# One VectorE order for another: maxima split early, routing masks made late, in an attention and mixture-of-experts block

## The chip, the cores and the metric

The kernel runs on one core of one Trainium2 chip. Its time is the device time of one execution in microseconds (us), median over runs. TensorE multiplies matrices into PSUM, VectorE and ScalarE work on rows in PSUM and SBUF, GpSimd works on SBUF and issues indirect DMAs, SyncE issues most other DMAs. The engines run their own queues in order and wait for each other by semaphores.

## What is computed

```
x = x + tanh(g_xattn) * attention(layernorm(x), ctx, ctx)      # x: 32 batches of 128 rows x 512
x = x + tanh(g_ffn)   * moe(layernorm(x))
attention: 32 query heads of 16, 8 key/value heads; softmax over 128 positions
moe:   logits = tanh(x Wg1^T) Wg2^T                            # 8 experts
       the 2 largest logits choose experts; softmax of the two weighs them
       expert: silu(x Wup^T + bup) Wdown^T + bdown             # 512 -> 256 -> 512
```

## The kernel before

Phase 1 goes over the 32 batches in a software pipeline of 39 steps (`pipeline`, lines 66 to 74): step s works on eight batches at once, each at another stage. `b0` = s is loaded and gets its row statistics, `b1` is normalised, `b2` gets its scores and row maxima, `b3` its transposed scores, `b4` the weighted sum, `b5` the residual and second normalisation, `b6` the routing logits, `b7` the places of its rows in the experts' lists. Steps 0 to 11 and 28 to 38 are written out; steps 12 to 27 are a loop with four steps to a pass. Phase 2 then runs the experts over 78 tiles of 128 rows, and the results are gathered and mixed. The order of work on each engine is the order in which `step` of that engine is written.

What the change and the prediction speak of, by line:

- L985 and L1008, TensorE: scores(0) to scores(3), four groups of score matmuls into the one tile `s_ps`, each with matmuls of the transposed scores between. A group may overwrite `s_ps` when the maxima of the group before are done.
- L770, VectorE: maxima(0) to maxima(3), the row maxima of those four groups, into `nmax`.
- L778 and L780, VectorE: the split of a batch's maxima into a bf16 part `hi` and the rest `lo` (`nm_parts`). L1032, TensorE, transposes them (behind L1025, the first routing matmul); a matmul with them (L1016) later subtracts the maxima.
- L844, L854, L859, L861 and L787, VectorE: the indices of the two largest logits, their cast to float (`idxf`), the two masks `m1`, `m2` over the 8 experts, and the sum `m12` of the masks. L1039 and L1040, TensorE, the rank matmuls, count rows per expert with `m12`; L1044 (routing logits), L964 (weighted_sum) and scores(2) stand behind them.
- L655 and L663, VectorE: reciprocal of the softmax sum, and "attend", the normalised attention output. L461, GpSimd, then adds the residual into `x_res`; L800 takes its statistics on VectorE.
- L849 and L856, VectorE: statistics and aggregate of a new batch. L476 and L478, GpSimd, make the inverse deviation of it, and L455, GpSimd, behind them, the rest `w_lo` of a chunk of the experts' weights. L795, VectorE, normalises with it.
- L470, GpSimd: the indirect DMAs that scatter rows to the experts' lists.
- L693 to L738, VectorE: routing tables, three pieces behind each step from step 30 on.

Of the kernel before, what the change touches and what calls it, by code (L numbers as in the profile page):

```python
# [19 lines left out]
ALU = mybir.AluOpType  # L20
# [5 lines left out]
KV, G, HD = 8, 4, 16  # L26
H = KV * G
E, HE = 8, 256
# [26 lines left out]
def valid(b, n=B):  # L55

    return not isinstance(b, int) or 0 <= b < n


def wait(eng, sem, value):  # L60

    if not isinstance(value, int) or value > 0:
        eng.wait_ge(sem, value)
# [34 lines left out]
def block_kernel(nc, x_d, ctx_d, gx_d, gf_d, wg1_d, wg2_d, w_d, bup_d, bdn_d, out_d):  # L98
# [5 lines left out]
    with top:  # L104
        def sb(name, shape, dt, stack=top):
            return stack.enter_context(nc.sbuf_tensor(name, shape, dt))

        def sem(name):
            return top.enter_context(nc.semaphore(name))
# [10 lines left out]
        e_diff = sb("e_diff", [P, E * E], F32)  # L120
# [43 lines left out]
        nmax = [sb(f"nmax{i}", [P, H], F32, p1) for i in range(2)]  # L164
        nm_parts = sb("nm_parts", [P, D], BF16, p1)
# [23 lines left out]
        idx8 = sb("idx8", [P, E], U32, p1)  # L189
        idxf = sb("idxf", [P, 2], F32, p1)  # L190
        m1 = [sb(f"m1_{i}", [P, E], F32, p1) for i in range(2)]
        m2 = [sb(f"m2_{i}", [P, E], F32, p1) for i in range(2)]
# [56 lines left out]
        s_done, max_done = sem("s_done"), sem("max_done")  # L249
        nm_hi, nm_lo, nmt_done, nmt_copied = sem("nm_hi"), sem("nm_lo"), sem("nmt_done"), sem("nmt_copied")  # L250
# [8 lines left out]
        top_done, idx_done, idxf_done, masks_done, m12_done, gap_done = (  # L259
            sem(n) for n in ("top_done", "idx_done", "idxf_done", "masks_done", "m12_done", "gap_done"))  # L260
# [31 lines left out]
        def ring2(b, p, per=16):  # L292

            return (b - p) * (per // 2) + per

        def ring4(b, q, per):

            return (b - q) * (per // 4) + per
# [341 lines left out]
        def _(dve):  # L640
            v = nc.vector
# [9 lines left out]
            def weights_sum(b, grp):  # L651

                o = bank_b[:, :].rearrange("p (g k c) -> p g k c", g=G, c=32)
                dve.wait_ge(on_done, 2 * b + grp + 1)
                v.reciprocal(rden[:, :].rearrange("p (g k) -> p g k", g=G), o[:, :, :, HD]).then_inc(rden_done, 1)  # L655

            def attend(b, q, grp):

                o = bank_b[:, :].rearrange("p (g k c) -> p g k c", g=G, c=32)
                dve.wait_ge(rden_done, 2 * b + grp + 1)  # L660
                if grp == 0:
                    wait(dve, scattered[q], ring4(b - RING, q, 32))
                v.tensor_tensor(  # L663
                    z[q][:, :].rearrange("p (k g d) -> p g k d", g=G, d=HD)[:, :, 4 * grp:4 * grp + 4, :],
                    o[:, :, :, 0:HD],
                    rden[:, :].rearrange("p (g k) -> p g k", g=G).unsqueeze(3).to_broadcast([P, G, 4, HD]),
                    ALU.mult).then_inc(att_done, 1)
# [86 lines left out]
            def step(s, u):  # L754
                b0, p0_ = s - O_LOAD, (u - O_LOAD) % 2
                b1, p1_ = s - O_NORM, (u - O_NORM) % 2
                b2, p2_ = s - O_S, (u - O_S) % 2
                b3, p3_ = s - O_ST, (u - O_ST) % 2
                b4, q4 = s - O_OUT, (u - O_OUT) % RING
                b5, p5_, q5 = s - O_GATE, (u - O_GATE) % 2, (u - O_GATE) % RING  # L760
                b6, p6_ = s - O_ROUTE, (u - O_ROUTE) % 2
                b7, p7_, q7 = s - O_SLOT, (u - O_SLOT) % 2, (u - O_SLOT) % RING

                def maxima(j):

                    half, i = j // 2, j % 2
                    dve.wait_ge(s_done, 4 * b2 + j + 1)
                    out = (nmax[p2_][:, :].rearrange("s (g k) -> s g k", g=G)[:, 2 * i:2 * i + 2, 4 * half:4 * half + 4]
                           .rearrange("s g (r c) -> s r g c", r=2))
                    v.tensor_reduce(out, s_ps[:, :].rearrange("s (r g c t) -> s r g c t", r=2, g=2, c=2),  # L770
                                    X_AXIS, ALU.max, negate=True).then_inc(max_done, 1)

                if valid(b3):
                    hi, lo = (nm_parts[:, :].rearrange("s (n c) -> s n c", c=HD)[:, :, j:j + 1] for j in range(2))
                    src = nmax[p3_][:, :].unsqueeze(2)
                    dve.wait_ge(max_done, 4 * b3 + 4)
                    wait(dve, nmt_done, b3)
                    v.tensor_copy(hi, src).then_inc(nm_hi, 1)  # L778
                    dve.wait_ge(nm_hi, b3 + 1)
                    v.tensor_tensor(lo, src, hi, ALU.subtract).then_inc(nm_lo, 1)  # L780
                if valid(b2):
                    maxima(0)
                if valid(b5):
                    weights_sum(b5, 1)
                if valid(b7):
                    dve.wait_ge(masks_done, 2 * b7 + 2)
                    v.tensor_tensor(m12[p7_][:, :], m1[p7_][:, :], m2[p7_][:, :], ALU.add).then_inc(m12_done, 1)  # L787
                if valid(b5):
                    attend(b5, q5, 1)
                if valid(b2):  # L790
                    maxima(1)
                if valid(b1):
# [51 lines left out]
                    v.max_index(idx8[:, :], top8[:, :], lg_sb[p6_][:, :]).then_inc(idx_done, 1)  # L844
                if valid(b2):
                    maxima(3)
                if valid(b0):
                    dve.wait_ge(x_loaded[p0_], ring2(b0, p0_))
                    v.bn_stats(st_n[:, :], x_in[p0_][:, :]).then_inc(n_stats, 1)  # L849
                if valid(b0):  # L850
                    dve.wait_ge(n_stats, b0 + 1)
                if valid(b6):
                    dve.wait_ge(idx_done, b6 + 1)
                    v.tensor_copy(idxf[:, :], idx8[:, 0:2]).then_inc(idxf_done, 1)  # L854
                if valid(b0):
                    v.bn_aggr(mv_n[:, :], st_n[:, :]).then_inc(n_mv, 1)  # L856
                if valid(b6):
                    dve.wait_ge(idxf_done, b6 + 1)
                    v.tensor_scalar(m1[p6_][:, :], e_diff[:, 0:E], idxf[:, 0:1], None,  # L859
                                    ALU.is_equal).then_inc(masks_done, 1)  # L860
                    v.tensor_scalar(m2[p6_][:, :], e_diff[:, 0:E], idxf[:, 1:2], None,  # L861
                                    ALU.is_equal).then_inc(masks_done, 1)
                if isinstance(s, int) and s >= TAB0:
                    for n in range(3 * (s - TAB0), min(3 * (s - TAB0) + 3, 15)):
                        tables(0, n)

            pipeline(dve, step, STEPS, LOOP0, NA + O_SLOT, RING)
            dve.wait_ge(run_done, B)
            dve.wait_ge(w_lo_done, B)
# [300 lines left out]
```

## Time and profile before

| what | before |
|---|---|
| median of 3 runs | 760.76 us (760.4 to 761.66) |
| span of the profiled execution, first to last instruction | 759.1 us |
| TensorE busy | 662.6 us, 87% |
| VectorE busy | 555.8 us, 73% |
| ScalarE busy | 383.8 us, 51% |
| GpSimd busy | 295.9 us, 39% |
| chain that ended last: TensorE, VectorE | 69%, 13% |

The profiled execution is one single execution; its span lies 1.7 us under the median of the runs, which also hold what lies around the span. Phase 1 ends near 421 us. Busy shares are averages over phases; for this change the steps of phase 1 have to be read one by one. In the timelines a row gives the start, the duration, the engine, the line, the operation, the written and the read tiles, and the idle time in front of it with its releaser.

### The profile page before, as it was taken

The numbers are of one execution on the slowest core, as the hardware profiler recorded it, in microseconds if no ns is written. First come the engines' busy times: TensorE is split into PE (matmuls) and PEld (weight loads), VectorE is DVE, ScalarE is ACT, GpSimd is POOL, SyncE is SP. The second block draws the span as 40 slices with busy tenths as digits, with TensorE's granted clock in tenths as the row PEclk, the third lists the DMA queues.
The fourth block names the chain that finished last, engine by engine and source line by source line (L and its number), as shares of the span: only waits on it lengthen the run. The fifth ranks groups of instructions, "written<-read, shape, count | busy, mean of one in ns | idle before, by whom it ended". The sixth has DMA issues, their size and how long they took to land.

```text
span 759.1 us, 17887 instructions
## 1 busy us (share of the span) xinstructions
PE 662.6 (87%) x5232; PEld 456.0 (60%) x5232; DVE 555.8 (73%) x1541; ACT 383.8 (51%) x706; POOL 295.9 (39%) x406
## 2 busy tenths in 40 slices
PE   3789999999999999998897799999999999798500
PEld 1445555555555555554543698889998998686400
DVE  3478888888888888888874467767666678687534
ACT  2267777777677777776653233333333334444300
POOL 4133555555564555554435200000000036677574
PEclk9999999999999999999998699999999999999955
DMA  4622444444344443443223844444455477999897
GB/s 148 229 79 87 138 152 146 132 151 149 133 141 137 149 136 132 154 147 115 98 85 131 305 159 142 152 149 146 156 178 182 154 236 238 356 355 341 283 375 244
DMA packets 67847, 135.15 MB, mean 178 GB/s; under 512 B 8640, under 2 KB 12736, under 8 KB 67520
## 3 DMA queue, kind: packets, MB, share of 16 engines
q1 hardware_dynamic: 46432, 81.28, 32.0%
q0 software_dynamic: 10240, 33.56, 12.6%
q10 hardware_dynamic: 11104, 19.42, 8.3%
q8 instruction: 37, 0.61, 0.3%
q14 instruction: 34, 0.28, 0.1%
HBM read 76.04 MB, written 58.20 MB: 177 GB/s over the span
## 4 chain that ended last, share of the span: by engine, by line
PE 69%; DVE 13%; DMA 7%; issue 5%; POOL 4%; ACT 1%; DVEq 0%; POOLq 0%; SPq 0%; ACTq 0%
PE s_ps L985 12%; PE bank_a L964 8%; DVE nmax L770 7%; PE st_ps L1008 7%; PE st_ps L1118 4%; PE st_ps L1119 4%; PE st_ps L1120 4%; PE s_ps L1102 4%; POOL y_late L514 3%; PE bank_b L973 3%; PE st_ps L1016 3%; DMA out<-r_in 2%; PE bank_c L1025 2%; PE bank_b L1131 2%; PE bank_q L1068 2%
## 5 line engine op out<-in xcount | busy, mean ns | idle before, releaser
L770 DVE TENSOR_REDUCE nmax<-s_ps 128x8 f32<-128x1024 f32 x128 | 156.5, 1222 | 62.6 <-PE s_ps L985 61.3
L985 PE MATMUL s_ps<-k_t,q_t 32*128 32x256 f32 x1024 | 151.8, 415 | 18.8 <-DVE nmax L770 15.1
L545 ACT ACTIVATE probs<-st_ps 128x1024 f32<-128x1024 f32 x128 | 131.1, 1024 | 69.2 <-PE st_ps L1016 65.7
L1008 PE MATMUL st_ps<-q_t,k_t 32*128 32x512 f32 x512 | 145.5, 644 | 0.3
L985 PEld LDWEIGHTS s_ps<-k_t,q_t 32*128 32x128 f32 x1024 | 92.2, 192 | 71.0 <-DVE nmax L770 49.5
L493 POOL DMA_INDIRECT y<-expert_out,rows_all x42 | 42.2, 1005 | 193.1 <-DMA expert_out<-y_sb 183.3
L1118 PE MATMUL st_ps<-w_hi,zh 128*128 x312 | 95.2, 305 | 0.7 <-DVE zl L891 0.7
L1119 PE MATMUL st_ps<-w_lo,zh 128*128 x312 | 88.3, 283 | 0.0
L1120 PE MATMUL st_ps<-w_hi,zl 128*128 x312 | 88.1, 283 | 0.0
L629 ACT ACTIVATE t_sb<-u_sb 128x256 f32<-128x256 f32 x78 | 32.6, 418 | 90.4 <-DVE u_sb L899 90.4
L470 POOL DMA_INDIRECT slots<-z,slot_i x64 | 64.3, 1005 | 16.4 <-issue 16.0
L964 PE MATMUL bank_a<-probs,v_aug 128*32 128x512 f32 x512 | 68.2, 605 | 0.0
L1118 PEld LDWEIGHTS st_ps<-w_hi,zh 128*128 128x128 f32 x312 | 59.9, 192 | 1.1 <-issue 1.1
L1119 PEld LDWEIGHTS st_ps<-w_lo,zh 128*128 128x128 f32 x312 | 60.1, 193 | 0.0
L1120 PEld LDWEIGHTS st_ps<-w_hi,zl 128*128 128x128 f32 x312 | 59.7, 191 | 0.0
L891 DVE TENSOR_TENSOR zl<-s_ps,zh 128x512 fp32r<-128x512 f32 x78 | 53.9, 691 | 7.0 <-ACT zh L616 2.6
L461 POOL TENSOR_TENSOR x_res<-x_res,z 128x512 f32<-128x512 f32 x32 | 40.5, 1266 | 25.0 <-DVE z L663 25.0
L1016 PE MATMUL st_ps<-nm_t,pick 32*128 32x512 bf16 x256 | 49.1, 376 | 0.0
L1102 PE MATMUL s_ps<-ident_f,z_s 128*128 128x128 f32 x312 | 48.1, 279 | 1.0 <-DVEq L870 0.9
L616 ACT ACTIVATE zh<-s_ps 128x512 fp32r<-128x512 f32 x78 | 46.3, 593 | 1.7 <-PE s_ps L1102 1.7
L552 ACT ACTIVATE o_sb<-bank_a 128x512 f32<-128x512 f32 x64 | 38.6, 602 | 16.1 <-PE bank_a L964 16.1
L1102 PEld LDWEIGHTS s_ps<-ident_f,z_s 128*128 128x128 f32 x312 | 39.3, 144 | 12.1 <-issue 1.3
(149 smaller groups left out, 1407.1 us busy)
## 6 DMA issues: line engine op xcount, KB each, us to landing
expert_out<-y_sb SPq DMA_DIRECT2D x78, 256.0 KB, 2.7
z_s<-slots ACTq DMA_DIRECT2D x74, 256.0 KB, 2.7
x_in<-in_x SPq DMA_DIRECT2D x32, 256.0 KB, 2.7
wst<-in_w SPq DMA_DIRECT2D x32, 256.0 KB, 2.6
x_res<-in_x SPq DMA_DIRECT2D x32, 256.0 KB, 2.8
x_scratch<-x_res SPq DMA_DIRECT2D x32, 256.0 KB, 2.0
r_in<-x_scratch SPq DMA_DIRECT2D x21, 256.0 KB, 5.7
out<-r_in SPq DMA_DIRECT2D x21, 256.0 KB, 5.4
```

The lines of the kernel that those rows point to most:

```text
L470: g.indirect_dma_start(out=slots_d[int(split_at(b7))], out_offset=bass.IndirectOffsetOnAxis(ap=slot_i[q7][:, j:j + 1], axis=0), in_=z[q7][ ...
L545: a.activation(out, st_ps[:, :].rearrange("t (k n) -> t k n", k=2), ACT.Exp, scale=HD ** -0.5).then_inc(exp_done[half], 1)
L770: v.tensor_reduce(out, s_ps[:, :].rearrange("s (r g c t) -> s r g c t", r=2, g=2, c=2), X_AXIS, ALU.max, negate=True).then_inc(max_done, 1)
L891: v.tensor_tensor(zl[p][:, :], bank[p][:, :], zh[p][:, :].bitcast(F32), ALU.subtract).then_inc(zl_done, 1)
L964: last = t_.matmul(bank_a[32 * j:32 * j + 32, :], v_aug[r][:, 32 * k:32 * k + 32], probs[:, k * G * S:(k + 1) * G * S], start=True, stop=True,
L985: last = t_.matmul(s_ps[:, HALF * rr + 2 * P * gg:HALF * rr + 2 * P * (gg + 1)], q_t[r2][row:row + ROWS32, P * g_:P * (g_ + 1)], k_t[r2][r ...
L1008: t_.matmul(st_ps[:, HALF * rr:HALF * (rr + 1)], k_t[r][row:row + ROWS32, P * i:P * (i + 1)], q_t[r][row:row + ROWS32, :], start=True, sto ...
L1016: last = t_.matmul(st_ps[:, HALF * rr:HALF * (rr + 1)], pick[i][row:row + ROWS32, :], nm_t[p][row:row + ROWS32, :], start=False, stop=True ...
L1102: last = t_.transpose(bank[p][:, P * c:P * c + P], z_s[r][:, P * c:P * c + P], ident_f[:, :])
L1118: t_.matmul(o, zh[p][:, P * c:P * c + P], w_hi[:, cols], start=(c == 0), stop=False)
L1119: t_.matmul(o, zh[p][:, P * c:P * c + P], w_lo[:, cols], start=False, stop=False)
L1120: last = t_.matmul(o, zl[p][:, P * c:P * c + P], w_hi[:, cols], start=False, stop=(c == DC - 1))
```

## The change

On VectorE, `hi` and `lo` of a batch are made at the end of the step that found its maxima, `hi` right behind maxima(3) and `lo` behind the statistics, instead of at the start of the next step. The index cast, the two masks and their sum move from the end of a step (the sum: from between the reciprocal and attend) to the next step, behind maxima(0): the cast between the reciprocal and attend, the masks and their sum behind attend.

```diff
-                if valid(b3):
-                    hi, lo = (nm_parts[:, :].rearrange("s (n c) -> s n c", c=HD)[:, :, j:j + 1] for j in range(2))
-                    src = nmax[p3_][:, :].unsqueeze(2)
-                    dve.wait_ge(max_done, 4 * b3 + 4)
-                    wait(dve, nmt_done, b3)
-                    v.tensor_copy(hi, src).then_inc(nm_hi, 1)
-                    dve.wait_ge(nm_hi, b3 + 1)
-                    v.tensor_tensor(lo, src, hi, ALU.subtract).then_inc(nm_lo, 1)
                 if valid(b2):
                     maxima(0)
                 if valid(b5):
                     weights_sum(b5, 1)
                 if valid(b7):
+                    dve.wait_ge(idx_done, b7 + 1)
+                    v.tensor_copy(idxf[:, :], idx8[:, 0:2]).then_inc(idxf_done, 1)
+                if valid(b5):
+                    attend(b5, q5, 1)
+                if valid(b7):
+                    dve.wait_ge(idxf_done, b7 + 1)
+                    v.tensor_scalar(m1[p7_][:, :], e_diff[:, 0:E], idxf[:, 0:1], None,
+                                    ALU.is_equal).then_inc(masks_done, 1)
+                    v.tensor_scalar(m2[p7_][:, :], e_diff[:, 0:E], idxf[:, 1:2], None,
+                                    ALU.is_equal).then_inc(masks_done, 1)
                     dve.wait_ge(masks_done, 2 * b7 + 2)
                     v.tensor_tensor(m12[p7_][:, :], m1[p7_][:, :], m2[p7_][:, :], ALU.add).then_inc(m12_done, 1)
-                if valid(b5):
-                    attend(b5, q5, 1)
                 if valid(b2):
                     maxima(1)
...
                 if valid(b2):
                     maxima(3)
+                if valid(b2):
+                    hi, lo = (nm_parts[:, :].rearrange("s (n c) -> s n c", c=HD)[:, :, j:j + 1] for j in range(2))
+                    src = nmax[p2_][:, :].unsqueeze(2)
+                    dve.wait_ge(max_done, 4 * b2 + 4)
+                    wait(dve, nmt_done, b2)
+                    v.tensor_copy(hi, src).then_inc(nm_hi, 1)
                 if valid(b0):
                     dve.wait_ge(x_loaded[p0_], ring2(b0, p0_))
                     v.bn_stats(st_n[:, :], x_in[p0_][:, :]).then_inc(n_stats, 1)
                 if valid(b0):
                     dve.wait_ge(n_stats, b0 + 1)
-                if valid(b6):
-                    dve.wait_ge(idx_done, b6 + 1)
-                    v.tensor_copy(idxf[:, :], idx8[:, 0:2]).then_inc(idxf_done, 1)
+                if valid(b2):
+                    dve.wait_ge(nm_hi, b2 + 1)
+                    v.tensor_tensor(lo, src, hi, ALU.subtract).then_inc(nm_lo, 1)
                 if valid(b0):
                     v.bn_aggr(mv_n[:, :], st_n[:, :]).then_inc(n_mv, 1)
-                if valid(b6):
-                    dve.wait_ge(idxf_done, b6 + 1)
-                    v.tensor_scalar(m1[p6_][:, :], e_diff[:, 0:E], idxf[:, 0:1], None,
-                                    ALU.is_equal).then_inc(masks_done, 1)
-                    v.tensor_scalar(m2[p6_][:, :], e_diff[:, 0:E], idxf[:, 1:2], None,
-                                    ALU.is_equal).then_inc(masks_done, 1)
```

The order on VectorE in a steady step before, from behind maxima(3) of one step to maxima(1) of the next (`st_n` and `mv_n` are statistics and aggregate, `nm_parts` the halves, `m_1` masks and their sum, the L663 row attend):

```order
L849 BN_STATS st_n<-x_in 128x6 [waits x_loaded1]
L854 CAST idxf<-idx 128x2 [waits idx_done,n_stats]
L856 BN_AGGR mv_n<-st_n 128x2
L859 TENSOR_SCALAR m_1<-e_diff,idxf 128x8 [waits idxf_done]
L861 TENSOR_SCALAR m_1<-e_diff,idxf 128x8
L778 CAST nm_parts<-nmax 128x32 [waits nmt_done,max_done]
L780 TENSOR_TENSOR nm_parts<-nmax,nm_parts 128x32 [waits nm_hi]
L770 TENSOR_REDUCE nmax<-s_ps 128x2x2x2 [waits s_done]
L655 RECIPROCAL rden<-bank_b 128x16 [waits on_done]
L787 TENSOR_TENSOR m_1<-m_1 128x8 [waits masks_done]
L663 TENSOR_TENSOR z<-bank_b,rden 128x4x4x16 [waits rden_done]
L770 TENSOR_REDUCE nmax<-s_ps 128x2x2x2 [waits s_done]
```

Seven instructions stand between maxima(3) and maxima(0), three behind. In the changed kernel the same stretch of VectorE reads (the lines of the changed file: L852 and L860 are the halves, L855 and L862 the statistics, L779 the cast, L784 to L789 masks and sum):

```order
L852 CAST nm_parts<-nmax 128x32 [waits nmt_done,max_done]
L855 BN_STATS st_n<-x_in 128x6 [waits x_loaded1]
L860 TENSOR_TENSOR nm_parts<-nmax,nm_parts 128x32 [waits nm_hi,n_stats]
L862 BN_AGGR mv_n<-st_n 128x2
L770 TENSOR_REDUCE nmax<-s_ps 128x2x2x2 [waits s_done]
L655 RECIPROCAL rden<-bank_b 128x16 [waits on_done]
L779 CAST idxf<-idx 128x2 [waits idx_done]
L663 TENSOR_TENSOR z<-bank_b,rden 128x4x4x16 [waits rden_done]
L784 TENSOR_SCALAR m_1<-e_diff,idxf 128x8 [waits idxf_done]
L786 TENSOR_SCALAR m_1<-e_diff,idxf 128x8
L789 TENSOR_TENSOR m_1<-m_1 128x8 [waits masks_done]
L770 TENSOR_REDUCE nmax<-s_ps 128x2x2x2 [waits s_done]
```

Now four stand between maxima(3) and maxima(0), six behind, and the sum of the masks comes behind attend.

VectorE again, at the end of step 31, where pieces of the routing tables (L702 onwards) stand in front of the next maxima(0):

```order
 L770 TENSOR_REDUCE nmax<-s_ps 128x2x2x2
-L849 BN_STATS st_n<-x_in 128x6
-L854 CAST idxf<-idx 128x2
-L856 BN_AGGR mv_n<-st_n 128x2
-L859 TENSOR_SCALAR m_0<-e_diff,idxf 128x8
-L861 TENSOR_SCALAR m_0<-e_diff,idxf 128x8
+L852 CAST nm_parts<-nmax 128x32
+L855 BN_STATS st_n<-x_in 128x6
+L860 TENSOR_TENSOR nm_parts<-nmax,nm_parts 128x32
+L862 BN_AGGR mv_n<-st_n 128x2
 L702 MEMSET drop 128x1
```

The halves come ahead of the tables instead of behind them; the masks leave this place.

## Rows read from the trace of the kernel before

**Rows 1.** Busy by stretch, one pass: us; PE, PEld, DVE, ACT, POOL; clock, DMA:
```profile
221.62:268.14 46.52, 45.58 (x422) 24.73 (x420) 39.89 (x132) 33.36 (x57) 24.82 (x37) 1.00 0.45 141
```

**Rows 2.** Timeline of VectorE, one steady step: start us, us, engine, line, operation, tiles:
```profile
210.10 1.23 DVE L770 TENSOR_REDUCE nmax<-s_ps 128x8 f32<-128x1024 f32 x1 [0.81 <-PE s_ps L985]
211.24 0.68 DVE L849 BATCH_NORM_STATS2 st_n<-x_in 128x6 f32<-128x512 f32 x1
...
212.04 0.17 DVE L856 BATCH_NORM_AGGREGATE mv_n<-st_n 128x2 f32<-128x6 f32 x1
212.16 0.23 DVE L859 TENSOR_SCALAR m<-e_diff,idxf 128x8 f32<-128x8 f32 x1
212.30 0.22 DVE L861 TENSOR_SCALAR m<-e_diff,idxf 128x8 f32<-128x8 f32 x1
212.44 0.23 DVE L778 CAST nm_parts<-nmax 128x32 bf16<-128x32 f32 x1
212.70 0.29 DVE L780 TENSOR_TENSOR nm_parts<-nmax,nm_parts 128x32 bf16<-128x32 f32 x1
212.83 1.22 DVE L770 TENSOR_REDUCE nmax<-s_ps 128x8 f32<-128x1024 f32 x1
213.97 0.24 DVE L655 RECIPROCAL rden<-bank_b 128x16 f32<-128x16 f32 x1
214.13 0.27 DVE L787 TENSOR_TENSOR m<-m 128x8 bf16<-128x8 f32 x1
214.33 0.41 DVE L663 TENSOR_TENSOR z<-bank_b,rden 128x256 f32<-128x256 f32 x1
...
221.62 1.23 DVE L770 TENSOR_REDUCE nmax<-s_ps 128x8 f32<-128x1024 f32 x1 [0.81 <-PE s_ps L985]
```

**Rows 3.** Timeline of TensorE, the same step:
```profile
212.13 0.38 PE L985 MATMUL s_ps<-k_t,q_t 32*128 32x256 f32 x2
...
213.64 0.40 PE L1032 MATMUL bank_q<-ident_b,nm_parts 128*128 128x128 bf16 x4
214.10 0.48 PE L985 MATMUL s_ps<-k_t,q_t 32*128 32x256 f32 x2
...
215.39 0.18 PE L1039 MATMUL bank_b<-m,before 128*128 128x8 bf16 x1
...
216.83 0.48 PE L985 MATMUL s_ps<-k_t,q_t 32*128 32x256 f32 x2
```

**Rows 4.** Timeline of GpSimd, the same step:
```profile
213.12 1.26 POOL L455 TENSOR_TENSOR w_lo<-wst,w_hi 128x512 f32 x1
214.81 1.27 POOL L461 TENSOR_TENSOR x_res<-x_res,z 128x512 f32<-128x512 f32 x1 [0.44 <-DVE z L663]
```

**Rows 5.** Timelines of GpSimd and VectorE, first step of a loop pass:
```profile
224.66 1.27 POOL L455 TENSOR_TENSOR w_lo<-wst,w_hi 128x512 f32 x1
...
224.70 1.22 DVE L770 TENSOR_REDUCE nmax<-s_ps 128x8 f32<-128x1024 f32 x1
...
226.00 0.10 DVE L787 TENSOR_TENSOR m<-m 128x8 bf16<-128x8 f32 x1
```

**Rows 6.** Timelines of GpSimd and VectorE, steps 31 and 32 with routing tables:
```profile
352.25 1.25 POOL L455 TENSOR_TENSOR w_lo<-wst,w_hi 128x512 fp32r<-128x512 f32 x1
...
352.60 1.00 DVE L778 CAST nm_parts<-nmax 128x32 bf16<-128x32 f32 x1
...
365.68 1.17 DVE L710 TENSOR_TENSOR drop<-row 128x7 f32<-128x7 f32 x1
```

**Rows 7.** Timelines of GpSimd and VectorE, a step near the end of phase 1:
```profile
397.19 1.04 POOL L470 DMA_INDIRECT slots<-z,slot_i  x1 [0.16 <-issue]
...
397.79 0.42 DVE L861 TENSOR_SCALAR m<-e_diff,idxf 128x8 f32<-128x8 f32 x1
```

**Rows 8.** Timeline of TensorE, step 6, where maxima(0) are done early:
```profile
63.54 0.40 PE L1032 MATMUL bank_q<-ident_b,nm_parts 128*128 128x128 bf16 x4
63.87 0.48 PE L985 MATMUL s_ps<-k_t,q_t 32*128 32x256 f32 x2
```

## The prediction, made before the changed kernel was run

> **What bounds the kernel now.** I read the busy times by stretch first, then the timelines of VectorE, TensorE and GpSimd over one steady step of phase 1. Over one pass of the loop (four steps, 46.52 us) TensorE is busy 45.58 us at granted clock 1.00, VectorE 39.89 us and GpSimd 24.82 us [rows 1]. So TensorE sets the pace, and whatever holds its queue up costs the step. All times below are counted from the start of the fourth maxima, maxima(3), at 210.10 [rows 2]; the step lasts 11.52 us.
>
> VectorE: maxima(3) at 0, batch statistics at 1.14, aggregate at 1.94, masks at 2.06 and 2.20, the halves `hi` at 2.34 and `lo` at 2.60, maxima(0) at 2.73, reciprocal at 3.87, the sum of the masks (L787) at 4.03, attend (L663) at 4.23 to 4.64 [rows 2]. TensorE: transposes of the halves at 3.54, scores(1) at 4.00, rank matmuls (L1039) at 5.29 and scores(2) at 6.73 [rows 3]. Behind the rank matmuls stand, on the same queue, L1044, weighted_sum and scores(2), so a late mask sum would stop TensorE itself. GpSimd: `w_lo` (L455) from 3.02 to 4.28, then the residual sum `x_res` (L461) from 4.71 to 5.98; that one is released by attend, 0.07 after its end [rows 2, 4].
>
> Look at who meets GpSimd. The mask sum reads two SBUF tiles; it lasts 0.27 us here and ends at 4.30, 0.02 behind the end of `w_lo` [rows 2, 4]. Behind a loop branch it starts at 226.00, after `w_lo` has ended (225.93), and lasts 0.10 [rows 5]. In the table step, `hi`, a cast from SBUF to SBUF, begins inside `w_lo` and lasts 1.00 instead of 0.23: it ends 0.10 behind `w_lo` [rows 2, 6]. The mask L861 lasts 0.42 in a step where a GpSimd scatter is being issued, and ends 0.02 before that one ends [rows 7]. So VectorE work of these forms waits until the GpSimd instruction is through.
>
> **The change, part by part.** GpSimd, TensorE, ScalarE and SyncE keep their orders; no DMA is added, and on VectorE the same operations run in another order. Everything is about where they now fall.
>
> *Halves behind maxima(3).* `hi` must now wait for the maxima in front of it: 1.23 plus the 0.03 seen between the end of `hi` and `lo` [rows 2], so it starts at 1.26. Statistics follow 0.14 later, at 1.40; they take 0.68 and a wait of 0.04; `lo` at 2.12, aggregate at 2.25, VectorE free at 2.34. But maxima(0) needs scores(0), whose last matmul ends at 2.41 [rows 3]; with the usual 0.09 it starts at 2.50, not 2.73. TensorE could take scores(1) 0.33 behind the start of the transposes [rows 8] instead of 0.46 [rows 3]: a gain of at most 0.13 per step. `lo` is 0.48 earlier, which nobody waits for in a steady step: the transposes start at 3.54, long after both.
>
> *Aggregate later.* It moves from 1.94 to 2.25, and with it GpSimd's chain: `w_lo` runs from 3.33 to 4.59. The normalisation that needs this chain comes after maxima(1), so its own delay is covered; if that cover were gone it would cost 0.31.
>
> *Index cast and masks behind maxima(0).* The reciprocal comes at 3.64, the cast `idxf` at 3.80: inside `w_lo`. It is the same operation from SBUF to SBUF as the `hi` of [rows 6], so I let it wait to 4.61. Attend is queued behind it and begins 0.07 before that end, as it does behind the mask sum today [rows 2], at 4.54 to 4.95. That releases `x_res` at 5.02, to 6.29. The masks start at 4.88 and 5.02 (0.34 and 0.14 spacing), their sum is ready to start at 5.29, **0.27 after `x_res` has begun**. It has two SBUF inputs, just like today, and should wait for the end of `x_res`: 6.31. The rank matmuls follow 0.05 later (the lag from maxima(0) to scores(1) [rows 2, 3]), at 6.36 instead of 5.29: +1.07. If the second mask waits too, and the sum behind it, it is 6.49, +1.20; if the masks come first and push `x_res` to 5.25, it is 6.59, +1.30. I take 1.20, since [rows 7] show a mask held.
>
> Maxima(1) is queued behind the mask sum and slips with it, to about 6.4; scores(2) needs it, but not before the rank matmuls and 1.44 more of TensorE's own work, so this second delay is covered by the first. The 0.13 gained at scores(1) disappears in the same wait.
>
> *How many steps.* Masks exist from step 7 on; steps 7 to 30 are 24. In three of them (16, 20 and 24, the first of a loop pass) the branch makes VectorE later: maxima(0) comes 3.08 after the maxima(3) at 221.62 instead of 2.73 [rows 2, 5], and all that hangs on it 0.35 later already today. There the cast still waits for `w_lo`, so the new end is the same, and the step loses 1.20 - 0.35, some 0.8.
> Sum: 21 x 1.20 = 25.2, plus 3 x 0.8 = 2.4.
>
> *Steps 31 to 33, with the routing tables.* Here maxima(0) gains: the hold of `hi` (1.00) and of L710 (1.17) goes, because both then come before `w_lo` [rows 6], and `hi`, `lo` or the masks leave the stretch: about 1.2, 1.4 and 0.3 are gained, together 2.9. Behind maxima(0) the rank matmuls stood 2.56 later [rows 2, 3]. Now the cast isn't held (`w_lo` is over), and the links are reciprocal 1.14, cast 0.16, attend 0.12 and 0.42, lag 0.07, `x_res` 1.27, sum and lag 0.08: 3.26, or 3.5 if a mask waits as well. That gives back 0.7 to 0.94 in each, 2.1 to 2.8. Ends: -0.8 and -0.1; I take -0.4, the middle.
>
> *Steps 34 to 38* have no maxima; the chain from index cast to mask sum has the same links in both orders, and the rank matmuls wait for other work. Nothing, plus or minus 0.3.
>
> Total +27.2 us. The profiled execution spans 759.1 us and the median of the three runs is 760.76, 1.7 above it; I add to the median: 760.8 + 27.2 = **788 us**. A measurement of this kernel can tell about 0.2%, 1.5 us, from no change.
>
> By the Trainium skill ("SBUF — State Buffer", section "Who interferes with whom") VectorE and GpSimd share one port pair under an exclusive lock: a cast or tensor_scalar in a two-port mode, or any VectorE instruction with two SBUF inputs against a GpSimd one that reads SBUF, waits for the whole of whichever started first. The trace agrees where it can be seen: the mask sum ends 0.02 behind `w_lo`. By that rule a mask that starts first also makes `x_res` wait; that is the second case below, 791 us.
>
> **The cases.**
> 1. *As worked out* (0.45): 788, between 784 (1.07 per step) and 790.
> 2. *The masks hold `x_res` off* (0.15): both start before it, `x_res` begins at 5.25, and the sum waits it out. 21 x 1.30 + 3 x 0.9 - 0.1 = 29.9: 791. Against it: GpSimd's small operations run beside masks today with no sign of a delay.
> 3. *The cast isn't held* (0.20): with two elements per row it may pass where 32 did not. Attend then runs from 3.92 to 4.34, the first mask waits for `w_lo` to 4.61, `x_res` follows `w_lo` at 4.59 to 5.86, and the sum still comes behind it: rank at 5.95 to 6.2, +0.66 to +0.9. With 0.7 for the three loop starts and -0.8 for the table steps: 14 to 19, so 775 to 780.
> 4. *The sum gets ahead of `x_res`* (0.10): if GpSimd, kept off by cast and masks, starts only after 5.39, rank comes at 5.44, +0.15. 21 x 0.15 = 3.2, less about 3 in the table steps: 760.5, no change.
> 5. *Nothing is held: faster* (0.10). Place: the start of scores(1). It decides if the mask sum is done before 5.2, when TensorE gets there: unheld it would be at 4.8 (masks at 4.26 and 4.40, the sum at 4.67). Then the gain of 0.13 stays in 21 steps (2.7 at most), 0.4 in the three loop starts (1.2) and 2.9 in the table steps: 6.8 at most, I say 6: 755. For it speaks that VectorE's sum of work up to maxima(1) fits; against it that the mask sum overlapped by `w_lo` ends with it [rows 2, 4].
>
> **How the numbers follow.** The range takes in cases 1 to 3, 0.80 of the chance: from 774 to 792. Faster by over 0.2% is case 5, 0.10; within 0.2% is most of case 4, 0.07; slower is the rest, 0.83.
>
> **What would show it.** In the profile of the changed kernel: `idxf` long (up to 0.8) and ending with `w_lo`; the mask sum over 1 us long, ending with `x_res`; TensorE idle about 1.2 us before the rank matmuls, released by the mask sum; maxima(1) no longer waiting for scores(1); maxima(0) at 2.50 behind maxima(3); four steps taking about 51 us instead of 46.5. The prediction is wrong if the mask sum stays at 0.1 to 0.3 us with TensorE unheld, and its first step to fall would be that `x_res` keeps the sum waiting.

## The result, and the profile after

The changed kernel takes 789.12 us (median of 6 runs) against 760.86 us: ratio 1.0377, 95% interval 1.0349 to 1.0405, slower by 28.3 us. The profiled execution spans 786.8 us, 27.7 more than before.

From the page: the share of TensorE in the chain that ended last falls from 69% to 61%, that of VectorE rises from 13% to 20%, and a new member, the mask sum (now L789), has 4%.

```profile
span 786.8 us, 17890 instructions
PE 669.5 (85%) x5232; PEld 458.6 (58%) x5232; DVE 594.1 (75%) x1541; ACT 383.5 (49%) x706; POOL 295.6 (38%) x406
PE 61%; DVE 20%; DMA 8%; issue 5%; POOL 4%; ACT 1%; ACTq 0%; SPq 0%; POOLq 0%; DVEq 0%
```

The groups of VectorE by line (busy us, mean ns of one) name the two operations that grew. The kernel before, mask sum, cast and second mask:

```profile
L787 DVE TENSOR_TENSOR m<-m 128x8 bf16<-128x8 f32 x32 | 6.8, 214 | 0.1
L854 DVE CAST idxf<-idx 128x2 f32<-128x2 uint32 x32 | 5.4, 168 | 1.0
L861 DVE TENSOR_SCALAR m<-e_diff,idxf 128x8 f32<-128x8 f32 x32 | 7.6, 236 | 0.0
```

The same three in the changed kernel, and under them a row of the waits of TensorE (us in total, times, longest); before, this wait came once, with 1.7 us. The mask itself hardly changed.

```profile
L789 DVE TENSOR_TENSOR m<-m 128x8 bf16<-128x8 f32 x32 | 33.9, 1060 | 1.1
L779 DVE CAST idxf<-idx 128x2 f32<-128x2 uint32 x32 | 18.3, 571 | 0.1
L786 DVE TENSOR_SCALAR m<-e_diff,idxf 128x8 f32<-128x8 f32 x32 | 7.1, 220 | 0.0
...
PE bank_b L1039 <- DVE m L789: 32.1, 29, 1.7
```

The same steady step as in [rows 2], VectorE, from maxima(3) at 226.58:

```profile
226.58 1.23 DVE L770 TENSOR_REDUCE nmax<-s_ps 128x8 f32<-128x1024 f32 x1 [0.81 <-PE s_ps L985]
...
229.08 1.23 DVE L770 TENSOR_REDUCE nmax<-s_ps 128x8 f32<-128x1024 f32 x1
230.22 0.25 DVE L655 RECIPROCAL rden<-bank_b 128x16 f32<-128x16 f32 x1
230.38 0.80 DVE L779 CAST idxf<-idx 128x2 f32<-128x2 uint32 x1
231.10 0.41 DVE L663 TENSOR_TENSOR z<-bank_b,rden 128x256 f32<-128x256 f32 x1
231.43 0.21 DVE L784 TENSOR_SCALAR m<-e_diff,idxf 128x8 f32<-128x8 f32 x1
231.56 0.22 DVE L786 TENSOR_SCALAR m<-e_diff,idxf 128x8 f32<-128x8 f32 x1
231.81 1.11 DVE L789 TENSOR_TENSOR m<-m 128x8 bf16<-128x8 f32 x1
232.85 1.21 DVE L770 TENSOR_REDUCE nmax<-s_ps 128x8 f32<-128x1024 f32 x1
```

GpSimd and TensorE in it, which answer to [rows 3, 4]:

```profile
229.89 1.26 POOL L455 TENSOR_TENSOR w_lo<-wst,w_hi 128x512 f32 x1
231.59 1.31 POOL L461 TENSOR_TENSOR x_res<-x_res,z 128x512 f32<-128x512 f32 x1 [0.43 <-DVE z L663]
...
232.99 0.18 PE L1039 MATMUL bank_b<-m,before 128*128 128x8 bf16 x1 [1.19 <-DVE m L789]
```

The cast ends at 231.18, 0.03 behind the end of `w_lo` (231.15). The sum ends at 232.92, 0.02 behind the end of `x_res` (232.90), and the rank matmuls start 0.07 later, after 1.19 us in which TensorE stood still. VectorE itself never idles in this stretch: the wait is inside the sum's own duration. Four steps (one window of the changed kernel) take 50.62 us instead of 46.52 [rows 1], with as much TensorE work in them:

```profile
226.58:277.20 50.62, 45.53 (x422) 24.74 (x420) 45.71 (x133) 33.30 (x57) 24.97 (x37) 1.00 0.40 130
```

Where the 27.7 us of the two profiled executions lie, by the distance from one maxima(3) to the next in both timelines:

| stretch | after minus before | of it |
|---|---|---|
| up to step 6 (no masks yet) | +0.4 | |
| steps 7 to 30 | +28.7 | 20 steps of 1.10, loop starts 20 and 24 of 0.76; steps 14 and 16 (the third loop start) 1.6 more each |
| steps 31 to 33, with tables | +2.5 | 3.0 gained at maxima(0), 5.5 given back: 0.8 in step 32, 2.4 in each of the other two |
| steps 34 to 38 | 0.0 | |
| phase 2 | -3.9 | the same code (337.8 us from its first matmul to the end before, 333.9 after) |

The extra 1.6 us of steps 14 and 16 is TensorE at half its clock. In step 14 (windows and timeline of the changed kernel, columns as in [rows 1, 3]) it stands idle for 1.16 us before the rank matmuls at 166.41, and then runs at a granted clock of 0.50, that is 1.2 GHz; the weighted_sum matmuls behind them take 1.87 us, and 1.07 one group later at 1.00:

```profile
163.00:165.00 2.00, 2.00 (x24) 1.21 (x22) 2.00 (x6) 1.47 (x3) 1.58 (x2) 1.00 0.01 2
165.00:167.00 2.00, 0.84 (x14) 0.55 (x12) 1.97 (x4) 1.02 (x1) 1.32 (x1) 1.00 0.37 131
167.00:169.00 2.00, 2.00 (x12) 0.35 (x11) 1.93 (x7) 0.22 (x1) 0.01 (x1) 0.50 0.34 131
169.00:171.00 2.00, 2.00 (x16) 1.07 (x13) 0.28 (x1) 0.69 (x3) 0.73 (x2) 0.65 0.54 139
171.00:173.00 2.00, 2.00 (x17) 0.89 (x15) 2.00 (x11) 1.26 (x2) 0.09 (x1) 1.00 0.00 0
...
166.41 0.18 PE L1039 MATMUL bank_b<-m,before 128*128 128x8 bf16 x1 [1.16 <-DVE m L789]
...
166.86 1.87 PE L964 MATMUL bank_a<-probs,v_aug 128*32 128x512 f32 x8
...
171.37 1.07 PE L964 MATMUL bank_a<-probs,v_aug 128*32 128x512 f32 x8
```

### The profile page after: what moved, and what is told of

The parts are those of the page before. It is cut to its first block, busy times and chain, and to the rows that moved or that the text cites. A ratio compares the mean times of both kernels' runs of the same rounds, so it can differ in the third digit from the quotient of the medians.

```text
span 786.8 us, 17890 instructions
## 1 busy us (share of the span) xinstructions
PE 669.5 (85%) x5232; PEld 458.6 (58%) x5232; DVE 594.1 (75%) x1541; ACT 383.5 (49%) x706; POOL 295.6 (38%) x406
## 4 chain that ended last, share of the span: by engine, by line
PE 61%; DVE 20%; DMA 8%; issue 5%; POOL 4%; ACT 1%; ACTq 0%; SPq 0%; POOLq 0%; DVEq 0%
PE s_ps L985 10%; DVE nmax L770 8%; PE bank_a L964 8%; PE st_ps L1008 6%; DVE m L789 4%; PE st_ps L1118 4%; PE st_ps L1119 4%; PE st_ps L1120 4%; PE s_ps L1102 3%; POOL y_late L514 3%; DMA r_in<-x_scratch 3%; PE bank_b L973 2%; DMA y<-expert_out,rows_all 2%; PE bank_b L1131 2%; DVE idxf L779 2%
## 5 line engine op out<-in xcount | busy, mean ns | idle before, releaser
L985 PE MATMUL s_ps<-k_t,q_t 32*128 32x256 f32 x1024 | 155.4, 423 | 17.1 <-DVE nmax L770 14.0
L1008 PE MATMUL st_ps<-q_t,k_t 32*128 32x512 f32 x512 | 149.0, 659 | 0.3
L985 PEld LDWEIGHTS s_ps<-k_t,q_t 32*128 32x128 f32 x1024 | 94.6, 197 | 71.4 <-DVE nmax L770 42.7
L964 PE MATMUL bank_a<-probs,v_aug 128*32 128x512 f32 x512 | 71.3, 630 | 0.0
```

The source lines that it names most:

```text
L964: last = t_.matmul(bank_a[32 * j:32 * j + 32, :], v_aug[r][:, 32 * k:32 * k + 32], probs[:, k * G * S:(k + 1) * G * S], start=True, stop=True,
L985: last = t_.matmul(s_ps[:, HALF * rr + 2 * P * gg:HALF * rr + 2 * P * (gg + 1)], q_t[r2][row:row + ROWS32, P * g_:P * (g_ + 1)], k_t[r2][r ...
L1008: t_.matmul(st_ps[:, HALF * rr:HALF * (rr + 1)], k_t[r][row:row + ROWS32, P * i:P * (i + 1)], q_t[r][row:row + ROWS32, :], start=True, sto ...
```

## The experiments

The theory (T1): the mask sum and the cast wait for GpSimd instructions, the sum's wait is the loss, and the halves alone gain. Against it: the halves and the later `w_lo` cost (T2); the held cast costs (T3); or the sum is long for a reason of its own.

### Halves alone

Only `hi` and `lo` move; cast, masks, sum and attend stand as in the kernel before. Here and below the diff is against the changed kernel, cut to its core.

```diff
                 if valid(b7):
-                    dve.wait_ge(idx_done, b7 + 1)
-                    v.tensor_copy(idxf[:, :], idx8[:, 0:2]).then_inc(idxf_done, 1)
-                if valid(b5):
-                    attend(b5, q5, 1)
-                if valid(b7):
-                    dve.wait_ge(idxf_done, b7 + 1)
...
                     v.tensor_tensor(m12[p7_][:, :], m1[p7_][:, :], m2[p7_][:, :], ALU.add).then_inc(m12_done, 1)
+                if valid(b5):
+                    attend(b5, q5, 1)
...
+                if valid(b6):
+                    dve.wait_ge(idx_done, b6 + 1)
+                    v.tensor_copy(idxf[:, :], idx8[:, 0:2]).then_inc(idxf_done, 1)
...
```

> Only the halves are moved behind maxima(3); cast, masks, sum and attend stand where they stood in the kernel before. Theory T1 (the loss is the mask sum that waits for GpSimd's x_res, and the cast in front of it that waits for w_lo; the halves by themselves gain): hi and lo at 0.24 and 0.3 us, never held, also not in the table steps, maxima(0) 2.50 behind maxima(3); the mask sum meets w_lo, 0.31 later than before, and lasts up to 0.8 us, ending with w_lo, but attend then ends before TensorE gets to the rank matmuls: no loss there. 755 us, between 752 and 759: ratio 0.988 to 0.998. Theory T2 (the halves move, through the later aggregate and GpSimd's later w_lo, carries a good part of the loss): 765 us or more.

Measured: 756.49 us, ratio 0.9953 (0.992 to 0.9987), span 753.7. T2 falls. The steady step, VectorE and then GpSimd:

```profile
212.76 0.25 DVE L655 RECIPROCAL rden<-bank_b 128x16 f32<-128x16 f32 x1
212.93 0.76 DVE L779 TENSOR_TENSOR m<-m 128x8 bf16<-128x8 f32 x1
213.61 0.41 DVE L663 TENSOR_TENSOR z<-bank_b,rden 128x256 f32<-128x256 f32 x1
...
212.40 1.26 POOL L455 TENSOR_TENSOR w_lo<-wst,w_hi 128x512 f32 x1
```

The sum waits 0.76 us and ends 0.03 behind `w_lo`, yet nothing is lost: the rank matmuls start at 214.19 without a wait. Steps 7 to 30 take 0.04 to 0.15 us less each, loop starts 0.25 less, 2.4 in all. Of the table steps only the first gains much (0.87): in the next, L710, an operation with two SBUF inputs, still meets `w_lo`, since the masks ahead of it keep it back:

```profile
362.66 1.26 POOL L455 TENSOR_TENSOR w_lo<-wst,w_hi 128x512 fp32r<-128x512 f32 x1
...
362.68 1.27 DVE L710 TENSOR_TENSOR drop<-row 128x7 f32<-128x7 f32 x1
```

### The cast put back

```diff
-                if valid(b7):
-                    dve.wait_ge(idx_done, b7 + 1)
-                    v.tensor_copy(idxf[:, :], idx8[:, 0:2]).then_inc(idxf_done, 1)
...
+                if valid(b6):
+                    dve.wait_ge(idx_done, b6 + 1)
+                    v.tensor_copy(idxf[:, :], idx8[:, 0:2]).then_inc(idxf_done, 1)
```

> The changed kernel with the index cast alone put back behind the batch statistics, ahead of maxima(0); masks and their sum stay behind attend. T1: the cast lasts 0.1 us and attend comes at once behind the reciprocal, at 3.8 behind maxima(3); x_res then follows w_lo directly, from 4.6 to 5.9, and the sum still waits for its end: rank matmuls at 5.9 to 6.0, some 0.6 to 0.7 later than before, half of the loss left: 772 to 778 us. Theory T3 (the held cast is what costs, and the sum would come through without it): about 760 us. A sum that gets in between w_lo and x_res would also give about 760 us, with a sum of 0.1 to 0.3 us and x_res starting late.

Measured: 779.27 us, ratio 1.023 (1.019 to 1.027), so two thirds of the loss stay: T3 falls. The time lies above the 772 to 778 expected, and a normal step is 0.85 longer than before, not 0.6 to 0.7, because now the masks wait as well:

```profile
227.36 0.42 DVE L781 TENSOR_SCALAR m<-e_diff,idxf 128x8 f32<-128x8 f32 x1
227.69 1.31 DVE L783 TENSOR_SCALAR m<-e_diff,idxf 128x8 f32<-128x8 f32 x1
229.03 0.17 DVE L786 TENSOR_TENSOR m<-m 128x8 bf16<-128x8 f32 x1
...
226.48 1.26 POOL L455 TENSOR_TENSOR w_lo<-wst,w_hi 128x512 f32 x1
227.71 1.25 POOL L461 TENSOR_TENSOR x_res<-x_res,z 128x512 f32<-128x512 f32 x1
```

The first mask ends with `w_lo` (227.78 and 227.74), the second with `x_res` (229.00 and 228.96); the sum then finds GpSimd done and takes 0.17. So a mask is held like the sum, if GpSimd is already at work: when the second one starts (227.69), `w_lo` is still running.

### `x_res` waits for the mask sum

```diff
                     pool.wait_ge(att_done, 2 * b5 + 2)
+                    if valid(b7):
+                        pool.wait_ge(m12_done, b7 + 1)
                     g.tensor_tensor(x_res[p5_][:, :], x_res[p5_][:, :], z[q5][:, :], ALU.add).then_inc(res_done, 1)
```

> The changed kernel with one wait more: GpSimd's x_res also waits for the mask sum. VectorE's order is that of the changed kernel. T1: the cast is still held by w_lo (0.8 us, ending 4.6 behind maxima(3)), the sum is not held (0.1 to 0.3 us) and done at about 5.4, rank matmuls at 5.45, only 0.15 to 0.2 later than before; x_res 0.4 us later, which its reader behind maxima(1) does not notice; the half-clock stretches of TensorE go. 760 to 765 us. T3 (the held cast is what costs) or a sum that is long for a reason of its own (order on VectorE): 780 us or more, with the sum still about 1 us long.

Measured: 759.42 us, ratio 0.9965 (0.9932 to 0.9997). One more wait on GpSimd takes back the whole loss, with VectorE's order untouched; the time lies just under the 760 to 765 expected. So the sum isn't long for a reason of its own; it takes 0.17 here:

```profile
215.66 0.79 DVE L781 CAST idxf<-idx 128x2 f32<-128x2 uint32 x1
...
217.08 0.17 DVE L791 TENSOR_TENSOR m<-m 128x8 bf16<-128x8 f32 x1
...
217.39 1.27 POOL L463 TENSOR_TENSOR x_res<-x_res,z 128x512 f32<-128x512 f32 x1 [0.97 <-DVE m L791]
...
217.31 0.18 PE L1041 MATMUL bank_b<-m,before 128*128 128x8 bf16 x1 [0.23 <-DVE m L791]
```

The cast is still held, and a normal step is only 0.15 longer than before. In the table steps the full 3.0 us are kept.

### The sum as a reduction

```diff
-        m1 = [sb(f"m1_{i}", [P, E], F32, p1) for i in range(2)]
-        m2 = [sb(f"m2_{i}", [P, E], F32, p1) for i in range(2)]
+        mm = [sb(f"mm_{i}", [P, 2 * E], F32, p1) for i in range(2)]
+        m1 = [mm[i][:, 0:E] for i in range(2)]
+        m2 = [mm[i][:, E:2 * E] for i in range(2)]
...
-                    v.tensor_tensor(m12[p7_][:, :], m1[p7_][:, :], m2[p7_][:, :], ALU.add).then_inc(m12_done, 1)
+                    with nc.allow_low_precision(reason="sums of 0 and 1"):
+                        v.tensor_reduce(m12[p7_][:, :], mm[p7_][:, :].rearrange("p (j e) -> p e j", j=2), X_AXIS, ALU.add).then_inc(m12_done, 1)
```

> The changed kernel with the mask sum written as a reduction over one tile that holds both masks (128x16 to 128x8): same place, same result, one SBUF input in place of two. If it is the second SBUF input that makes it wait for x_res: 0.1 to 0.3 us long beside a running x_res, rank matmuls at about 5.4 to 5.5 behind maxima(3), 760 to 765 us, the cast still held 0.8 us. If any VectorE instruction from SBUF to SBUF of this kind waits: still 1.1 us, 788 us.

Measured: 761.81 us, ratio 1.0006 (0.9981 to 1.0031). The reduction runs in the middle of `x_res` and takes 0.17:

```profile
217.98 0.22 DVE L787 TENSOR_SCALAR mm<-e_diff,idxf 128x8 f32<-128x8 f32 x1
218.23 0.17 DVE L791 TENSOR_REDUCE m<-mm 128x8 bf16<-128x16 f32 x1
...
218.00 1.32 POOL L462 TENSOR_TENSOR x_res<-x_res,z 128x512 f32<-128x512 f32 x1 [0.43 <-DVE z L664]
...
193.50 1.34 DVE L787 TENSOR_SCALAR mm<-e_diff,idxf 128x8 f32<-128x8 f32 x1
...
193.53 1.28 POOL L462 TENSOR_TENSOR x_res<-x_res,z 128x512 f32<-128x512 f32 x1 [0.43 <-DVE z L664]
```

The last two rows are from one of two steps of this profile in which the second mask was held, 1.34 us, and the step took 1.3 longer than before. The rows show the mask 0.02 to 0.03 ahead of `x_res` in both cases; when the mask got through, `x_res` took 1.32 instead of 1.28. So the second mask and `x_res` start in a dead heat in these steps, and the mask mostly gets through. By the Trainium skill ("SBUF — State Buffer", section "Who interferes with whom") a reduction never contends for the shared port pair on this chip, while tensor_scalar, a cast and an operation with two SBUF inputs can, and whoever issues first holds it. The traces agree on the reduction: 0.17 beside `x_res` against 1.11 for the two-input sum. Who comes first in the dead heat, they don't tell.

### `x_res` in two halves

```diff
-                    g.tensor_tensor(x_res[p5_][:, :], x_res[p5_][:, :], z[q5][:, :], ALU.add).then_inc(res_done, 1)
+                    for c in (slice(0, D // 2), slice(D // 2, D)):
+                        last = g.tensor_tensor(x_res[p5_][:, c], x_res[p5_][:, c], z[q5][:, c], ALU.add)
+                    last.then_inc(res_done, 1)
```

> The changed kernel with GpSimd's residual sum x_res cut into two halves of 256 columns, one behind the other; VectorE's order is that of the changed kernel. T1 (the mask sum waits for the one GpSimd instruction that is running, and is let in at its end): the sum is 0.4 to 0.6 us long in place of 1.1, ending with the first half of x_res, the rank matmuls come 0.4 to 0.6 us later than in the kernel before, 770 to 776 us. If GpSimd's second half gets in first, or the wait is for the whole residual sum: sum still 1.1 us, 788 us or a little more. If the halves are so short that no wait is seen: 762 us.

Measured: 771.61 us, ratio 1.0137 (1.0089 to 1.0185). The row of GpSimd takes both halves together; the first alone runs from 222.44 to 223.21:

```profile
222.66 0.57 DVE L791 TENSOR_TENSOR m<-m 128x8 bf16<-128x8 f32 x1
...
222.44 1.46 POOL L462 TENSOR_TENSOR x_res<-x_res,z 128x256 f32<-128x256 f32 x2 [0.43 <-DVE z L665]
```

The sum ends at 223.23, 0.02 behind the first half. It waits for one GpSimd instruction, and not for the second half. A normal step is 0.56 longer than before; in four steps the second mask was held too.

### Masks early, late only in the table steps

Halves behind maxima(3); cast, masks and sum as in the kernel before up to step 30, and as in the changed kernel after it; the sum as a reduction. The diff is against the halves alone.

```diff
+                if valid(b7) and isinstance(s, int) and s > TAB0:
+                    dve.wait_ge(idx_done, b7 + 1)
...
-                if valid(b6):
+                if valid(b6) and not (isinstance(s, int) and s >= TAB0):
                     dve.wait_ge(idx_done, b6 + 1)
...
```

`TAB0` is 30.

> A version meant to keep both gains: halves behind maxima(3); cast, masks and sum early as in the kernel before up to the first table step, and behind the reciprocal and attend in the steps after it; the sum as a reduction over one tile. T1: steps 7 to 30 as with the halves alone (11.42 us each, no wait before the rank matmuls), 2.4 us gained by step 30, and some 3 us in the three table steps: 754 us, between 751 and 757, ratio 0.988 to 0.995. If the table steps' gain is given back at the rank matmuls: 756.5, as with the halves alone.

Measured: 754.57 us, ratio 0.9913 (0.9875 to 0.995): the fastest median here. Steps 7 to 30 gain 2.4 us, as with the halves alone, and steps 31 to 33 gain 3.0 (1.22, 1.45 and 0.33), where the halves alone gained 0.95. That it is faster than the halves alone is read from these steps; the intervals of the two times overlap. Its table operation with two inputs is now ahead of `w_lo` and not held (0.16 against 1.27):

```profile
363.98 0.16 DVE L711 TENSOR_TENSOR drop<-row 128x7 f32<-128x7 f32 x1
...
364.19 1.25 POOL L456 TENSOR_TENSOR w_lo<-wst,w_hi 128x512 fp32r<-128x512 f32 x1
```

### Halves alone, the sum as a reduction

The edit is that of the reduction above, on the kernel with the halves alone.

> The halves alone (cast and masks early, as in the kernel before) with the mask sum as a reduction over one tile. T1: the sum, 0.76 us long and ending with w_lo with the halves alone, is 0.1 to 0.2 us long beside w_lo; attend comes 0.6 us earlier, which nobody waits for, since TensorE sets the pace: 756.5 us, within 0.2% of the halves alone. If attend was late there: 750 to 754 us.

Measured: 758.71 us, ratio 0.9959 (0.9926 to 0.9991), against 0.9953 with the halves alone. The sum's mean falls from 579 to 114 ns, and steps 7 to 30 gain 2.4 us as there: a wait of 0.76 us in front of attend that nobody else waits for costs nothing.

### Second profiles of both kernels

> The changed kernel once more, unaltered, for a second profile. The first has four places, behind steps 14 and 16 and in the table steps, where TensorE ran some microseconds at half its clock, each some 1.3 to 1.6 us. If these are a matter of the single execution: every undisturbed step 7 to 30 again 1.05 to 1.12 longer than before, but the stretches at half clock in other steps, or more or fewer of them. If they belong to the order of the work: the same steps again. Span 783 to 790 us.

Span 792.1, above the 783 to 790 expected. The undisturbed steps repeat (1.05 to 1.12). TensorE's half-clock stretches fall into steps 14 and 16 again, and also into 21 and 26, some 1.6 us each; in the table steps there is more of them, +4.0 instead of +2.5. So neither expectation holds alone: some places repeat, others belong to the execution. In two steps, 15 and 21, the second mask was held, which the first profile of this kernel doesn't have; step 15, at full clock, took 1.29 longer than before:

```profile
179.25 1.34 DVE L786 TENSOR_SCALAR m<-e_diff,idxf 128x8 f32<-128x8 f32 x1
```

> The kernel before once more, unaltered, for a second profile. From the first matmul of phase 2 (L1102) to the end the kernel before took 337.8 us, the changed one 333.9 and 334.2, although that code is the same in both. If this is a matter of the single execution: some other value between 332 and 338. If the change did reach into phase 2: 337 to 338 again. Steps 7 to 30 of phase 1: 277.99 us again, within 0.1.

Span 761.9. Steps 7 to 30 are equal to the first profile's within 0.04. Phase 2 took 336.3 us, between the 337.8 of the first profile and the 333.9 and 334.2 of the changed kernel: it varies with the execution. The profiles of the other kernels here, with the same phase 2, have 332.7 to 336.8, so nothing ties the 3.9 us to the change. The table steps lost 4.7 us to the half clock; here TensorE fell to 0.50 after waits of 1.25 and 0.65 us:

```profile
366.00:370.00 4.00, 2.10 (x22) 1.16 (x20) 3.82 (x14) 1.77 (x3) 1.90 (x3) 0.99 0.06 23
370.00:374.00 4.00, 4.00 (x26) 1.58 (x22) 2.55 (x4) 1.02 (x1) 1.26 (x1) 0.50 0.19 70
...
368.65 0.40 PE L1032 MATMUL bank_q<-ident_b,nm_parts 128*128 128x128 bf16 x4 [1.25 <-DVE nm_parts L780]
```

## Why the prediction was right, and where it was not

788 us were predicted, 789.12 measured; the mechanism is that of case 1.

- **Halves.** Maxima(0) come 2.50 behind maxima(3), as worked out. The gain of at most 0.13 per step is real where nothing takes it back: 0.04 to 0.15 with the halves alone. In the changed kernel it disappears in the wait, as said.
- **The cast held by `w_lo`.** Predicted from 3.80 to 4.61, measured 3.80 to 4.60. Two elements per row are enough (case 3, 0.20, fell). With the sum freed, the held cast and the later masks together still cost 0.15 per step, as the kernel with the waiting `x_res` shows.
- **The sum held by `x_res`.** Predicted to end at 6.31, measured 6.34. Removing that meeting in two ways, a wait for `x_res` and an operation with one input, brings the time back to 759.4 and 761.8. This step carried the prediction and is shown.
- **The term that was mis-sized: the second mask.** I took 1.20 per step, with the second mask held too; in the first profile it never was, and the step costs 1.10, nearer to the other end (1.07). The view [rows 7] was read rightly, as a mask can be held (1.31 with the cast put back), but here mask and `x_res` start together, and the mask mostly gets through. In the one full-clock step of the second profile where it didn't, the cost was 1.29. 21 normal steps at 1.10 instead of 1.20 are 2.1 us less.
- **Case 2 didn't come.** The second mask does start first, as that case has it, but it doesn't push `x_res` to 5.25: in the steady step shown `x_res` starts at 5.01 and lasts 1.31 instead of 1.27. It loses some 0.05 to the mask, so the rule that the prediction names for this case isn't borne out by these rows.
- **Loop starts.** 0.76, 0.8 taken.
- **Table steps.** The gain at maxima(0) was 3.0 (2.9 predicted); step 32 gave back 0.8, within the 0.7 to 0.94 predicted. With as much in steps 31 and 33 the three would have come out at -0.7 (-0.4 predicted); they came out at +2.5, with the half clock in those two.
- **Not foreseen: the half clock.** Two of steps 7 to 30 and two table steps lost about 1.6 us each to it, 6.5 us. Those of steps 7 to 30 come behind the new wait: no profile of another kernel here has one there. Those in the table steps aren't shown to be the change's, since the second profile of the kernel before lost 4.7 us there, and that of the halves with the reduction 3.2. All durations of the prediction came from rows at granted clock 1.00, and a wait of 1.1 us on TensorE was priced at 1.1 us.
- **Luck.** The smaller mask term (-2.1) and a shorter phase 2 (-3.9 between the two profiled executions) nearly cancel the half clock (+6.5). Without the two it would have come out near 795, above the range of 774 to 792. So the closeness of 1 us, and that the range holds, are not the merit of the working; the order of events in the step is.

## What to carry to other kernels

An operation that moves on an in-order engine takes its meetings with it: before moving a small VectorE operation with two SBUF inputs, a cast or a tensor_scalar, look at what GpSimd does at the new place, because it can grow to the length of a GpSimd instruction (0.2 to 1.1 us here). Whether that costs anything is decided by who stands behind it: the same sum held 0.76 us in front of attend was free, held 1.11 us in front of the rank matmuls it cost about 1.1 us in each of 21 steps, the greater part of the 28 us. The remedies are cheap: let the GpSimd instruction wait for the small one, write the sum as a reduction, or keep the early place where GpSimd is idle.

## What the runs showed of the hardware that was not expected

- A start in a dead heat between a mask (128x8) and a GpSimd sum goes either way. In steps 12 to 27 the rows show the mask 0.02 to 0.03 us ahead; of these 16 it was held in none and in 2 in the two profiles of the changed kernel, in 2 in the kernel with the reduction, and in 4 with `x_res` in halves. In the other 8 of steps 7 to 30 it is 0.09 ahead and was held in none of the four profiles.
- After some of the waits of 1.0 to 1.2 us in front of the rank matmuls TensorE ran at half its clock for 3 to 4 us, after most it did not: 2 of 24 in steps 7 to 30 of the first profile, 4 of 24 in the second. With the cast put back these waits were 0.64 to 0.94, and none of the 24 was followed by it. What decides between them was not tried.
- Three of the eleven profiled executions lost 1.9 to 4.3 us before any mask exists, most of it in step 4: 2.7 in the kernel with the cast put back, 1.3 in the kernel with the masks late only in the table steps, 3.6 in the halves with the reduction. In the first two TensorE's granted clock fell to 0.50 there (from 42 to 48 us and from 42 to 44 us); in the third the view gives 1.00, but its matmuls L1011 (L1008 of the kernel before) took 1.16 us between 42 and 48 us, as in the first (1.14), and not 0.63 as in the kernel before. Differences below that are read from steps, not from one span.
